# Convolution taps and scaled copies on 1024 columns in place of two halves of 512

## The diff under test

In the loop over pairs, ScalarE's first tap is one instruction on 1024 columns. It stands after the third of the four `decays`, where the second half's tap stood; the first half's tap stood ahead of all of them. VectorE's three further taps are one instruction each on 1024 columns, after the state chain and ahead of `scores(1)`; the first half's three stood ahead of `scores(0)`. The copies `xs` and `xw` are one instruction each on 1024 columns, wait for both halves of the transposes, and signal both halves together at the end. The taps of B and C at the end of a group stay in halves, and TensorE's list is the same.

```diff
--- before.py
+++ after.py
@@ -518,19 +518,14 @@
                                                      bias=v[:, NEG_ACS + 2 * c + h:NEG_ACS + 2 * c + h + 1])
                             ins.then_inc(e_ready, 1)
 
-                        def tap(half):
-                            act.wait_ge(proj[1], slot_no(g, p) * 2 + half + 1)
-                            if half == 0:
-                                act.wait_ge(cpar_in[(1 + par) % 2], (g * 5 + pp + (3 + par) // 2 + 1) * 16)
-
-                                act.wait_ge(res_added, START + q + 1)
-                            first_tap(x_next, fa, half, cp)
-
-                        tap(0)
                         decays(0, 0)
                         decays(0, 1)
                         decays(1, 0)
-                        tap(1)
+                        act.wait_ge(proj[1], slot_no(g, p) * 2 + 2)
+                        act.wait_ge(cpar_in[(1 + par) % 2], (g * 5 + pp + (3 + par) // 2 + 1) * 16)
+                        act.wait_ge(res_added, START + q + 1)
+                        eng.activation(x_next[:, :], fa, ACT.Identity, bias=cp[:, TAPS:TAPS + 1],
+                                       scale=cp[:, TAPS - 1:TAPS]).then_inc(tap_first, 2)
                         decays(1, 1)
                         split_hi(1, slot_no(g, p) + 1)
 
@@ -622,6 +617,15 @@
                                              in1=dst[:, lo:hi], op0=ALU.mult, op1=ALU.add).then_inc(taps, 1)
                     if k < TAPS - 1:
                         dve.wait_ge(taps, no * 6 + at * 3 + k)
+
+            def taps_whole(dst, src, cp, no):
+
+                dve.wait_ge(tap_first, no * 2 + 2)
+                for k in range(1, TAPS):
+                    eng.scalar_tensor_tensor(out=dst[:, k:], in0=src[:, :SEQ - k], scalar=cp[:, TAPS - 1 - k:TAPS - k],
+                                             in1=dst[:, k:], op0=ALU.mult, op1=ALU.add).then_inc(taps, 2)
+                    if k < TAPS - 1:
+                        dve.wait_ge(taps, no * 6 + 2 * k)
 
             dve.wait_ge(scale_in, 16)
             eng.reciprocal(inv_raw[:, :], inv_raw[:, :]).then_inc(inv_ready, 1)
@@ -743,15 +747,13 @@
                         dve.wait_ge(vec_in[par], (g * (PPG // 2) + pp + 1) * 16)
 
                         dve.wait_ge(ydiag, START + q)
-                        for half in range(2):
-                            dve.wait_ge(x_turned, q * 2 + half + 1)
-                            cs = slice(half * CPB, (half + 1) * CPB)
-                            for dst, kind in ((xs, DT), (xw, WD)):
-                                w = v[:, kind + half * CPB * 2:kind + (half + 1) * CPB * 2]
-                                ins = eng.tensor_tensor(dst[:, cs, :].rearrange("p c (h d) -> p (c h) d", h=2),
-                                                        ps_t[:, half, :].rearrange("p (n d) -> p n d", d=HEAD_DIM),
-                                                        w.unsqueeze(2).to_broadcast([P, CPB * 2, HEAD_DIM]), ALU.mult)
-                            ins.then_inc(xs_ready, 1)
+                        dve.wait_ge(x_turned, q * 2 + 2)
+                        for dst, kind in ((xs, DT), (xw, WD)):
+                            w = v[:, kind:kind + 2 * NCH]
+                            ins = eng.tensor_tensor(dst[:, :, :].rearrange("p c (h d) -> p (c h) d", h=2),
+                                                    ft.rearrange("p (n d) -> p n d", d=HEAD_DIM),
+                                                    w.unsqueeze(2).to_broadcast([P, 2 * NCH, HEAD_DIM]), ALU.mult)
+                        ins.then_inc(xs_ready, 2)
 
                         def scores(h):
 
@@ -760,7 +762,6 @@
                             eng.scalar_tensor_tensor(out=em[:, h, :], in0=em[:, h, :], scalar=1.0, in1=g_T[:, :],
                                                      op0=ALU.min, op1=ALU.mult).then_inc(m_ready, 1)
 
-                        taps_of(x_next, fa, 0, cp, conv_no(g, p))
                         scores(0)
 
                         dve.wait_ge(yoff_done, START + q)
@@ -777,7 +778,7 @@
                                                          scalar=v[:, DEC + 2 * c + h:DEC + 2 * c + h + 1],
                                                          in1=fn[:, c * CH + h * HEAD_DIM:c * CH + (h + 1) * HEAD_DIM],
                                                          op0=ALU.mult, op1=ALU.add).then_inc(s_step, 1)
-                        taps_of(x_next, fa, 1, cp, conv_no(g, p))
+                        taps_whole(x_next, fa, cp, conv_no(g, p))
                         scores(1)
 
                         dve.wait_ge(wo_hi_ready, START + q + 1)
```

## What the kernel has to compute

```python
zxbcdt = hidden_states @ in_proj_w.T                  # gate z, x, B, C, dt
conv = conv1d(xBC, conv_w, causal, depthwise, 4 taps)
xBC = silu(conv + conv_b)                             # x: 128 heads of 64; B, C: 8 groups of 128
dt = softplus(dt + dt_bias)
xs = x * dt
A_cumsum = cumsum(A * dt) per chunk
Y_diag = (C B^T * L) @ xs                             # inside a chunk
states = B^T @ (decay_states * xs), carried on over the chunks
Y_off = C @ states * exp(A_cumsum)
y = (Y_diag + Y_off + D * x) * silu(z)
out = x + rmsnorm(y) @ out_proj_w.T + ffn(layernorm(x))
```

## Where the time went without the edit

| quantity | value |
|---|---|
| median of 3 runs | 1753.01 us (1752.6 to 1753.85) |
| span of the profiled execution | 1752.8 us |
| TensorE matmul busy | 1696.5 us, 97% |
| VectorE busy | 1277.3 us, 73% |
| ScalarE busy | 961.1 us, 55% |
| GpSimd busy | 866.4 us, 49% |
| chain that ended last | TensorE 91%, VectorE 4% |
| taps of x, 512 columns, VectorE | 749 ns each |
| taps of x, 512 columns, ScalarE | 822 ns each (whole page) |

### Profiler output for the unedited kernel

How to read it: one execution, slowest core, us unless ns; L and a number is a source line. 1 busy time by engine, 2 the same in 40 slices (tenths; PEclk the granted TensorE clock), 3 DMA queues, 4 the chain that set the end, 5 groups by cost and what they waited for, 6 DMA issues and landing times.

```text
span 1752.8 us, 34312 instructions
## 1 busy us (share of the span) xinstructions
PE 1696.5 (97%) x10208; PEld 1434.0 (82%) x10208; DVE 1277.3 (73%) x2268; ACT 961.1 (55%) x2002; POOL 866.4 (49%) x514
## 2 busy tenths in 40 slices
PE   3499999999999999999999999999999999999999
PEld 3388888888888888888888888888888888888887
DVE  4877876688748886588766887488865887578874
ACT  3536663567526664366635675266643665356751
POOL 2806762367605674077623676056740776236760
PEclk9699999999999999999999999999999999999999
DMA  4032221122102222022211221012210222112211
GB/s 160 32 115 72 76 71 32 30 66 83 48 24 59 65 73 52 3 72 73 71 30 30 66 83 48 23 59 66 75 49 6 71 71 71 30 30 66 83 41 48
DMA packets 68718, 101.59 MB, mean 58 GB/s; under 512 B 28129, under 2 KB 28129, under 8 KB 68577
## 3 DMA queue, kind: packets, MB, share of 16 engines
q1 hardware_dynamic: 68704, 101.44, 19.8%
HBM read 95.54 MB, written 5.87 MB: 58 GB/s over the span
## 4 chain that ended last, share of the span: by engine, by line
PE 91%; DVE 4%; issue 1%; SPq 1%; DMA 1%; ACT 1%; POOL 0%; DVEq 0%; ACTq 0%; POOLq 0%
PE ps L848 43%; PE ps L1041 19%; PE ps L1008 7%; PE ps L995 6%; PE ps L974 6%; PE ps L953 4%; PE ps L969 3%; PE ps L902 1%; DVE b_T L621 1%; PE ps L867 1%; DMA xT<-q_scale_dram 1%; DVE y_lo L806 1%; PE ps L1025 1%; SPq L216 1%; DVE em L681 1%
## 5 line engine op out<-in xcount | busy, mean ns | idle before, releaser
L311 POOL TENSOR_TENSOR w_lo<-w_raw,w_hi 128x512 fp32r<-128x512 f32 x150 | 195.9, 1309 | 723.9 <-ACT w_hi L405 700.4
L848 PE MATMUL ps<-xn_hi,w_hi 128*128 128x512 f32 x1184 | 483.9, 409 | 18.5 <-POOL w_lo L311 18.5
L848 PE MATMUL ps<-xn_hi,w_lo 128*128 128x512 f32 x1184 | 465.4, 393 | 0.0
L848 PE MATMUL ps<-xn_lo,w_hi 128*128 128x512 f32 x1184 | 464.6, 392 | 0.0
L621 DVE SCALAR_TENSOR_TENSOR xT<-ps,cpar,xT 128x512 f32<-128x512 f32 (+3 forms) x390 | 292.0, 749 | 80.0 <-ACT xT L409 70.7
L517 ACT ACTIVATE em<-ps,vec 128x128 f32<-128x128 f32 x1024 | 278.4, 398 | 0.0
L848 PEld LDWEIGHTS ps<-xn_hi,w_hi 128*128 128x128 f32 x1184 | 224.6, 190 | 62.2 <-issue 20.7
L848 PEld LDWEIGHTS ps<-xn_hi,w_lo 128*128 128x128 f32 x1184 | 223.4, 189 | 50.3
L848 PEld LDWEIGHTS ps<-xn_lo,w_hi 128*128 128x128 f32 x1184 | 224.8, 190 | 40.8
L409 ACT ACTIVATE xT<-ps,cpar 128x512 f32<-128x512 f32 x130 | 106.9, 822 | 242.1 <-PE ps L848 242.1
L806 DVE TENSOR_TENSOR y_lo<-ys,y_hi 128x512 fp32r<-128x512 f32 x128 | 105.3, 828 | 167.0 <-ACT y_hi L560 167.0
(11 more groups left out here) (154 smaller groups left out, 2570.0 us busy)
## 6 DMA issues: line engine op xcount, KB each, us to landing
w_raw<-w_in_dram SPq DMA_DIRECT2D x150, 256.0 KB, 3.3
yoff<-exp_cumsum SPq DMA_DIRECT2D x128, 224.0 KB, 3.6
wo_raw<-w_out_dram SPq DMA_DIRECT2D x64, 256.0 KB, 2.6
pair_vectors<-ys SPq DMA_DIRECT2D x1, 2112.0 KB, 7.8
vec<-pair_vectors SPq DMA_DIRECT2D x64, 33.0 KB, 2.5
acc<-x_dram SPq DMA_DIRECT2D x2, 1024.0 KB, 6.6
acs_row<-acs_parts SPq DMA_DIRECT2D x128, 8.0 KB
out_dram<-acc SPq DMA_DIRECT2D x8, 256.0 KB, 2.0
```

What stands on the lines that cost most here:

```text
L311: eng.tensor_tensor(w_lo[slot][:, :], w_raw[slot][:, :], w_hi[slot][:, :].bitcast(F32), ALU.subtract).then_inc(lo_ready[slot], 1)
L848: ins = eng.matmul(dst[:, h, :], w[slot][:, kt * P:(kt + 1) * P], a[:, kt, h * HALF:(h + 1) * HALF], start=(kt == 0 and n == 0), stop=(kt ...
```

## Timing with the edit

Slower: a run takes 1.2% more time than it did.

The changed kernel takes 1773.95 us (median of 4 runs, 1772.62 to 1775.45) against 1753.28 us before (1752.60 to 1753.85): a ratio of 1.0118, interval 1.0104 to 1.0133, or 20.7 us more. Over 64 pairs that is 0.32 us a pair. The mean granted clock of the profiled executions is the same, 0.989, so the clock has no part in it.

The account below looks back on a forecast made before the run. TensorE was taken to bound the loop over channel pairs. Slips at the first spread and second masking summed to 0.15 to 0.4 us a pair, likeliest 0.19 us, 12 us over 64 pairs: 1765 us against 1753, range 1753.5 to 1780.

Parts of the forecast that it names:

- Removed work buys nothing: Loop over channel pairs: TensorE busy all 18.00 us against VectorE's 14.82, so removed VectorE and ScalarE work gains nothing by itself.
- The wait at the first spread: First spread matmul: signal of the copies at 8.15 instead of 7.04, weight load slips about 0.27 us, costing 0.15 to 0.3 us a pair.
- The wait behind the taps: End of the pair: second masking, behind three whole taps, ends near 1020.5 to 1020.7, wanted at 1020.57; 0 to 0.15 us more.
- The sum: Spread slip plus late masking: 0.15 to 0.4 us on each of 64 pairs, 10 to 25 us; likeliest 0.19 us, 12 us.
- the two terms: Per pair, 0.15 to 0.3 us at the first spread and 0 to 0.15 us at the second masking.
- What was called harmless: ScalarE: last decays about 0.8 us later, before anyone needs them; next x's SiLU about 1.6 us later, still ahead of transposes.
- The later transfer of the cumulative-sum rows: Issued behind the output weights, which wait for the delayed VectorE; a late landing would add more, no size given.

## Looking back

### Why the prediction was right, and what it had too small

**The main cause.** TensorE sets the pace of the loop over pairs, and two signals that it waits for now come later than it could use them. One is VectorE's signal that the scaled copies are done, which the first matmul of the cumulative sums' spread waits for; the other is its signal that the second masking is done, which the intra-chunk matmuls wait for. Each alone costs nearly 0.2 us a pair. With the copies alone made whole the kernel took 1764.62 us, 10.5 us over the kernel before; with the taps alone made whole and late, 1767.15 us, 13.0 us over. The change has both and took 20.7 us more. With the copies in halves and one whole tap left out, so that VectorE's work behind the state chain was 1.4 us shorter, it was 1753.44 us, level with the kernel before at 1753.49.

**Removed work buys nothing: right.** I argued that TensorE was busy for all of a pair's stretch, so that less VectorE work could not help. VectorE's busy time fell by 34.1 us and ScalarE's by 17.4, and the time rose.

**The wait at the first spread: right in place and size.** I held that one signal at the end of both whole copies, about 1.1 us later than that of the first half, comes after the spread matmul's turn, and counted 0.15 to 0.3 us a pair. In the trace of the changed kernel the matmuls for the new states slid by 0.17 us in the pair whose timeline was read and by 0.18 on average over all pairs; with the copies alone whole they slid by 0.19 us, and the kernel took 10.5 us more. The weight load slipped by 0.31 us and not 0.27: it starts 0.11 us after the copies' end, where I had counted almost nothing. The copies themselves cost no more than in halves: 1.13 us from start to start against twice 0.60. The signal costs, because it covers both.

**The wait behind the taps: right in kind, taken too low.** The prediction put the second masking's end about where TensorE wants it and gave that 0 to 0.15 us. It costs 0.14 us on average in the changed kernel, the upper end of that, and 0.18 us in the pair whose timeline was read; with the taps whole and late and the copies put back in halves it costs 0.20 us, outside it. The masking's end was placed well, but partly by luck: it came 1.59 us later and I had 1.58, because the three taps' row grew by 1.73 us (from 2.32 to 4.05) and VectorE started them 0.15 us earlier after the new states, and I had neither. What was missing is the way of the signal: TensorE starts 0.13 us after the masking's end. A masking that ends just when TensorE wants it is already late.

**The sum: the likeliest value was too low.** I named 0.15 to 0.4 us a pair as the span, though the two terms reach 0.45, and took 0.19 us, 12 us, as likeliest, which counts one wait and little of the other. Measured are 0.32 us a pair and 20.7 us. Both waits are there in every pair, so their middles had to be added: 0.22 and 0.08 us would have given 19 us from the very same terms.

**What was called harmless was so.** I had ScalarE's whole tap delay the last exponentials by about 0.8 us. In the pair whose timeline was read they start 1.61 us after the new states in place of 1.32, so by 0.3 us, and that cost nothing: the run with the same tap on ScalarE and one of VectorE's left out was level with the kernel before. The SiLU of the next x came 1.6 us later, as I had it, and both SiLUs ended 1.1 us before the transposes. The later transfer of the cumulative-sum rows, which I held open, did not show: with the taps whole and late and the copies in halves, the spread matmul's weight load came in its turn.

**The place costs, not the width.** With the first half's three taps moved behind the state chain, but all six still of 512 columns, the kernel took 1806.18 us, 52.7 us over the kernel before. Three whole taps in the same place need 3.97 us where six halves need 4.45, and so cost less. What the kernel before had right was to do half of the taps early, in time that VectorE now spends idle (183.0 us of waiting ahead of the masking; before, it waited there 70.7 us for ScalarE's first tap), and to keep that work out of the stretch that TensorE waits for.

### What to carry to other kernels

Merging two halves of a step saves a little on its own engine (0.07 us for a pair of scaled copies here) and takes away the early signal and the early slot of the first half. Before merging, look up where each consumer stands in the bounding engine's order and how long before its turn the signal arrives, and price the merge by that margin, less the 0.11 to 0.13 us that TensorE started after the end it waited for; here a margin of 0.86 us met a signal 1.07 us later, and one of 1.54 us a signal 1.59 us later, and each cost nearly 0.2 us in the pair whose timeline was read. When a step is put behind another to free one signal, follow what it was itself in time for: taking the masking ahead of the taps ended a wait of 0.2 us a pair and opened one of over 1 us.

### What the hardware showed that I had not expected

- The masking, 1.22 us when alone, took up to 2.11 us in the changed kernel and 2.65 us in a pair of the run that moved the second masking ahead of the whole taps. In the pairs whose timelines were read, the long ones overlapped a GpSimd operation that reads SBUF tensors. In the pair of 2.65 us the masking ended 1.09 us after GpSimd's operation had, and GpSimd's next one was held in turn (2.28 us in place of 1.27), so the two took turns. In the pair of the changed kernel whose timeline was read the long one is the first masking (2.06 us), and it cost nothing: the copy of the states behind it started 1.14 us after the first of the new states' matmuls, against 1.15 us with the copies in halves, where the same masking took 1.23 us.
- TensorE's intra-chunk matmuls start 0.13 us after the end of the masking that they wait for, in all 64 pairs of the changed kernel and of the one with the copies in halves.
- Doubling the width of a scaled copy took its duration from 0.68 to 1.22 us. The Trainium skill, VectorE: DVE Perf Modes, section "The TRN2 errata — SBUF-src ops pay a fixed extra latency per instruction", has (N+151)/0.96 ns for a float32 tensor_tensor addition of N columns, an estimate of 0.69 and 1.22 us; the trace agrees, for multiplications that read PSUM. By durations a merge saves 0.14 us, by starts (1.13 against twice 0.60) half of that, since neighbouring copies overlap.
- A slip of 0.31 us of one of TensorE's weight loads cost about 0.2 us, because the next load followed closer (0.13 us), while the list of waits has 22.5 us for the spread in the kernel with the change and 22.9 us with the copies alone whole, where the time rose by 10.5 us. Wait rows of TensorE name the place, and the distance between the starts gives the size.
